# Upper rows through two DMA queues, and four unread products instead of eight behind the small matrices

### Which function is being tuned?

```python
def attn(Z_in, A, r, B, C):            # Z_in is layer-normed
    X = Z_in[:, :256, :]               # the "upper rows"
    Y = Z_in[:, 256:, :]
    U = einsum('ij,bjn->bin', B, X)
    W = einsum('ij,bjn->bin', C, X)
    att = relu(einsum('bdn,bdm->bnm', U, W))
    att = att.at[:, 2047, 2047].set(0.0)
    X_out = X + einsum('ij,bjm->bim', A, einsum('bdn,bnm->bdm', X, att))
    Y_out = Y + r * einsum('bdn,bnm->bdm', Y, att)
    return concatenate([X_out, Y_out], axis=1)

x = Z_in
x = x + layernorm(attn(layernorm(x)))
x = x + layernorm(ffn(layernorm(x)))   # ffn: silu(x gate^T) * (x up^T), then down^T
```

### Which lines change?

The second row tile's two pieces (`jt` = 1) are requested by ScalarE through its own DMA queue, the first row tile's by SyncE as before. The unread products behind the product of the small matrices are four instead of eight; the 17 before it stay.

```diff
     for k, (lo, hi) in enumerate(XCUT):
         for jt in range(2):
             xtop_ld[(jt, k)] = pg.dma(
-                "sync", f"xt{jt}{k}", xr[:, 2 + jt, lo:hi],
+                ("sync", "scalar")[jt], f"xt{jt}{k}", xr[:, 2 + jt, lo:hi],
                 t_xtop.ap()[jt * P:(jt + 1) * P, lo:hi])
     bc_t = pg.dma("gpsimd", "bc", bcb[:, :, :, :], t_bc.ap()[:, 0:2],
                   [xtop_ld[(0, 0)]])
...
         tok_bank[LNB[kt]] = (g_t[-1],)
-    idle(8, [])
+    idle(4, [])
```

### What did one profiled run look like?

How to read it: one execution, slowest core, us unless ns; L and a number is a source line. 1 busy time by engine, 2 the same in 40 slices (tenths; PEclk the granted TensorE clock), 3 DMA queues, 4 the chain that set the end, 5 groups by cost and what they waited for, 6 DMA issues and landing times.

```text
span 1045.7 us, 12874 instructions; the slowest of 8 cores (1041.7 to 1045.7 us)
## 1 busy us (share of the span) xinstructions
PE 1007.7 (96%) x4797; PEld 465.4 (45%) x4893; DVE 590.6 (56%) x814; ACT 289.0 (28%) x427; POOL 52.6 (5%) x99
## 2 busy tenths in 40 slices
PE   6999999999999999999999999999999999999993
PEld 2445444444444444444444444444444444444441
DVE  4755666644654655555555555555554655554576
ACT  3645676622111111112112111111121111112266
POOL 0000000110001001001000010010010010001010
PEclk8999999999999999999999999999999999999997
DMA  8503331768326527428329229238248247339489
GB/s 234 113 1 121 121 122 81 139 110 134 61 41 105 97 41 118 84 41 133 69 41 154 48 46 156 41 61 141 41 71 131 43 82 118 57 65 166 116 126 196
DMA packets 18348, 101.09 MB, mean 97 GB/s; under 512 B 2160, under 2 KB 2288, under 8 KB 9456
## 3 DMA queue, kind: packets, MB, share of 16 engines
q0 software_dynamic: 13680, 75.77, 43.9%
q1 hardware_dynamic: 4608, 24.50, 6.9%
HBM read 152.95 MB, written 16.78 MB: 162 GB/s over the span
## 4 chain that ended last, share of the span: by engine, by line
PE 86%; DMA 4%; DVE 3%; ACT 3%; issue 2%; POOL 0%; DVEq 0%; ACTq 0%; POOLq 0%
PE ps L822 45%; PE ps L860 28%; PE ps L455 5%; DMA dwb<-dw 3%; PE ps L424 3%; PE ps L755 3%; DMA bcb<-bc 1%; DVE xr L520 1%; ACT lc L480 1%; PE ps L373 1%; DVE acc L849 1%; ACT lc L557 0%; ACT pc L345 0%; PE ps L404 0%; DMA xr<-xtop 0%
## 5 line engine op out<-in xcount | busy, mean ns | idle before, releaser
L822 PE MATMUL ps<-bop,wr 128*128 128x512 bf16 x2299 | 516.4, 379 | 2.8
L822 PEld LDWEIGHTS ps<-bop,wr 128*128 128x128 bf16 x2352 | 230.0, 98 | 277.4 <-issue 0.3
L860 PE MATMUL ps<-dwb,hdn 128*128 128x512 bf16 x1322 | 305.4, 379 | 2.2 <-DMA dwb<-dw 0.9
L875 DVE TENSOR_TENSOR acc<-acc,ps 128x2048 f32<-128x2048 f32 x70 | 160.2, 2288 | 213.6 <-PE ps L860 213.6
L860 PEld LDWEIGHTS ps<-dwb,hdn 128*128 128x128 bf16 x1344 | 131.2, 98 | 160.6 <-issue 3.2
L795 ACT COPY tmp<-ps 128x512 f32<-128x512 f32 x126 | 73.3, 582 | 347.9 <-PE ps L822 347.9
L803 DVE TENSOR_TENSOR tmp<-tmp,ps 128x512 f32<-128x512 f32 x126 | 86.5, 686 | 93.0 <-ACT tmp L795 46.5
L455 PE MATMUL ps<-att,xT 128*128 128x512 bf16 x497 | 116.4, 379 | 1.2 <-DVE xT L352 0.3
L782 DVE TENSOR_TENSOR wr<-wr 128x1024 bf16<-128x1024 bf16 x168 | 114.2, 686 | 4.7 <-DMA wr<-gu 0.2
L733 ACT ACTIVATE sg<-tmp,cpks 128x512 bf16<-128x512 f32 x63 | 45.5, 722 | 237.1 <-DVE tmp L803 237.1
L455 PEld LDWEIGHTS ps<-att,xT 128*128 128x128 bf16 x512 | 49.2, 98 | 57.3 <-issue 1.3
(11 more groups left out here) (96 smaller groups left out, 405.7 us busy)
## 6 DMA issues: line engine op xcount, KB each, us to landing
wr<-gu POOLq DMA_DIRECT2D x44, 1024.0 KB, 10.2
dwb<-dw POOLq DMA_DIRECT2D x42, 512.0 KB, 17.7
xr<-x SPq DMA_DIRECT2D x8, 1024.0 KB, 6.5
y<-xr SPq DMA_DIRECT2D x8, 1024.0 KB, 3.9
y<-acc POOLq DMA_DIRECT2D x6, 1024.0 KB, 9.0
xr<-xtop SPq DMA_DIRECT2D x4, 512.0 KB, 9.0
x1r<-y SPq DMA_DIRECT2D x2, 1024.0 KB, 7.0
dsB<-dsr SPq DMA_DIRECT2D x1, 1024.0 KB, 12.9
```

What stands on the lines that cost most here:

```text
L822: t = pg.pe(lambda e, c=c: e.matmul(ps[:, bk, :], wr[:, m % WS, ws, c * P:(c + 1) * P], bop[:, bs, c, :], start=(k in (1, 2, 5) and c == 0 ...
L860: t = pg.pe(lambda e, gi=gi, li=li, hc=hc: e.matmul(ps[:, banks[hc], :], hdn[:, gi % HS, tt * P:(tt + 1) * P], dw_at(gi)[:, hc * MQ:(hc + ...
L875: acc_t[tt] = pg.dv(lambda e: e.tensor_tensor(dst, dst, src, ALU.add), [t, acc_t[tt]])
```

### How fast was the old version?

| what | value |
|---|---|
| time, median of 3 | 1046.93 us |
| the profiled execution's own time | 1047.22 us |
| its span on the slowest core (core 6) | 1045.7 us |
| spans of the 8 cores | 1041.7 to 1045.7 us |
| TensorE (PE) busy | 1007.7 us, 96% |
| VectorE (DVE) busy | 590.6 us, 56% |
| ScalarE (ACT) busy | 289.0 us, 28% |
| GpSimd (POOL) busy | 52.6 us, 5% |
| mean granted TensorE clock, by core | 0.990 to 0.993 |
| chain that ended last: PE | 86% of the span |
| chain that ended last: DMA | 4% of the span |

### What was expected?

TensorE's wait for the small matrices was taken to bound the first 25 us, with TensorE nearly always busy afterwards. Terms -0.9 + 0 + 0.7 = -0.2 gave 1046.7 us, no change; range 1044.2 to 1049.0.

### Did it help?

The edit hardly moved the run time (+0.18%).

With the change the kernel takes 1048.84 us (median of 20 runs) against 1047.10 us (20 runs of the kernel before beside them). The ratio is 1.0018, with a 95% interval of 1.0012 to 1.0025: slower by about 1.9 us. The ratio leaves out the executions in which the cores of one die ran at a lower granted clock; the medians take them in, so their difference is 1.7 us. The predicted range of 1044.2 to 1049.0 holds the median. The forecast of no change fails: the interval leaves 1 out, on the slower side.

A forecast was written before the change was run, and what follows sets the result against it.

The forecast's parts named there:

- The DMA engines are already full, so two queues bring a reordering, not more speed: Start of the kernel, 5:7: DMA engines full (share 1.04), so moving half the upper rows to another queue only reorders landings.
- For the transfers: 0, give or take 1.5 us: Upper rows' loads: first piece, releasing the small matrices' load, may land later, the last about as before; 0 ± 1.5 us.
- Four products less, so V can begin earlier, scores 0.9 us earlier: Before the scores: V's products begin near 18.5 instead of 19.7, scores near 21.4 instead of 22.26; -0.9 us.
- Holes in TensorE's work keep the clock low for longer, +0.7 at even odds: TensorE pauses before V and scores delay 2.4 GHz; about 3 us of scores at half speed cost 1.5 us; +0.7.
- The strongest way to the slower side: first piece 2 us later, small matrices 2 us later, clock late: Kernel start: first piece shares the engines, lands 2 us later, small matrices follow by 2 us, clock +1.5; 1049.5 us.

### Why was the prediction wrong?

The main cause is the second queue. Alone it made the kernel slower by a ratio of 1.0020 (1.0010 to 1.0029); four unread products instead of eight alone gave 1.0005 (0.9995 to 1.0015), no clear difference. It acts by the first piece of the upper rows, which lands at 8.75 us instead of 5.38 on the mean of the cores, and by what waits for that piece. After the change the chain of waits runs through the 17 unread products in front of the small matrices' product on 7 of the 8 cores, in two traces of the kernel before on none. How much of the 1.9 us goes through these products is not settled.

- "The DMA engines are already full, so two queues bring a reordering, not more speed": right. The last piece landed at 12.01 instead of 12.64 us and the small matrices at 14.06 instead of 13.93. The Trainium skill, page "DMA: Bandwidth & Descriptors", section "Issuing engines are not separate DMA queues", says that transfers started by different engines run on the same 16 DMA engines and interleave, and that starting them from several engines saves only the time to issue them. The trace agrees: the first pieces of the two queues landed 0.3 us apart (8.75 and 9.07) where they came 2.6 us apart before (5.38 and 8.00).
- "For the transfers: 0, give or take 1.5 us": this is the step that failed. The first piece was expected later, but only the small matrices' request was hung on it. The 17 unread products wait for it too, and they were left out of the sum. Before, they ended at 11.70 us, 2.2 us ahead of the small matrices; released 3.4 us later they end at 15.06 and use up that room. The small matrices' product then starts 0.87 us behind the landing instead of 0.13. Two runs bear on what this costs. With one queue, and only these products released later, by the third piece, the ratio was 1.0031 (1.0019 to 1.0043): late unread products are enough to make the kernel slower. With two queues, eight products behind and 13 of them instead of 17 in front it was 1.0005 (0.9996 to 1.0015) against 1.0020 (1.0010 to 1.0029) with 17: lower, but the intervals overlap.
- "Four products less, so V can begin earlier, scores 0.9 us earlier": too large, the second step that failed. It was read on core 6 alone, where the eight products ran at half clock (3.41 us, granted clock 0.50). From the start of the small matrices' product to the first score it took 6.01 us before and 5.73 after on the mean of the cores, a gain of 0.3 us. On five of the eight cores it took 5.6 us before already. There the scores wait not for the unread products but for ScalarE, which in its program order casts the small matrices' product first, then normalises its row tile and casts V. With two queues and all eight products it took 5.66 us, with one queue and four 5.67. In that last run the scores began at 19.36 us, against 20.07 and 20.40 in two traces of the kernel before, but there the small matrices landed early as well (13.56 us against 13.93 and 14.17). On core 1 of the kernel before the chain runs by ScalarE, from the small matrices' product (L260) to the scores (L424), and past the eight unread products:

```profile
13.66 0.39 PE ps L260 x2
...
14.40 0.09 ACT gT L264
...
17.76 0.80 ACT Xn L293
18.55 0.48 ACT V L351
...
19.27 4.87 PE ps L424 x14
```

- "Holes in TensorE's work keep the clock low for longer, +0.7 at even odds": the size was about right, the way not. There was no more half clock in all before 60 us, 3.41 us against 3.84 and 2.99 in two traces of the kernel before; more of it fell into the scores, 3.12 us against 1.64 and 0, on the mean of the cores at the 1.2 GHz level. The stage from the first score to the first product of attention and values grew to 20.4 us, from 19.7 and 18.9. That the missing four products moved it there is not shown: with them alone taken out 2.29 us of half clock fell into the scores, with the queues alone 1.62, in one trace each.
- "The strongest way to the slower side: first piece 2 us later, small matrices 2 us later, clock late": the right start, with the wrong follower on most cores. The small matrices came 0.13 us later on the mean; the unread products came 3.4 us later.

The sum by the traces, means of the cores: +0.9 to the start of the small matrices' product, -0.3 from there to the scores, +0.7 inside them, +0.3 behind, 1.6 us against 1.9 by the time; the prediction had 0, -0.9 and +0.7. Against the second trace of the kernel before it is +0.6, -0.4, +1.5 and +0.4, 2.2 us, so the share of the clock is not certain. That the range holds the time is owed to its width, for its sum pointed to the faster side; the measured ratio still lies within 0.2%, where the prediction put most of its chances.

Open: the rest of the queues' cost. With the full change and 13 products in front the ratio was 1.0014 (1.0005 to 1.0023), not clearly below the 1.0018 (1.0012 to 1.0025) with 17, so this pair does not show the saving. The time is that of the slowest core, and the queues spread the cores. With the queues alone, averaged over the runs, the mean core was 1.1 us longer (1044.17 against 1043.06) and the slowest 1.8 us (1046.23 against 1044.39). Where the first piece landed at 10.2 us or later (two cores each in the change and in both runs with 13 products, the small matrices still requested behind that piece), the small matrices landed at 15.0 to 17.4 us. Three attempts to part this from the queues themselves, by holding ScalarE's pieces back (twice) or by asking for the small matrices at once, each put another transfer in front, and none was faster than the change (1.0050, 1.0018, 1.0033). That two queues cost something in themselves is therefore not excluded.

### What carries over to other kernels?

Before a transfer is split over two queues, list everything that waits for each piece, fillers too: here, with the DMA engines full, the last piece hardly moved (12.64 to 12.01 us) and the first one came late (5.38 to 8.75). Filler work ahead of real work on an in-order engine has only the room between its end and the real work's input; read that room (here 2.2 us) before moving what releases the filler. Before work is taken out, see on how many cores it stands on the chain of waits: the eight unread products did on 2 of the 8 cores in one trace of the kernel before and on 4 in the other. Where the time is that of the slowest of several cores, look at the spread of a landing over the cores (4.9 to 5.9 us before, 7.0 to 10.5 after) as well as at its mean.

### What did the runs show of the hardware?

- Asking earlier brought a transfer hardly earlier: small matrices requested at 1.6 us, beside two queues of row pieces, landed at 13.38 us; requested at 9.0 us they landed at 13.87 (one trace each, means of the cores). The last row piece came later for it, 13.21 us instead of 11.78.
- The `jt` = 1 piece of the first column half, requested through ScalarE at about 6 us, when SyncE's second piece was already on its way, landed only at 11.61 us, against 8.00 with all four pieces in one queue.
- Where the half clock falls differs between executions of the same kernel: two traces of the kernel before had 1.64 us and none of it inside the scores, with 3.84 and 2.99 us in all before 60 us.
